# Shared mask products, spread stack loads and a direct path for the negated rows

## The diff under test

It has four parts. A maximum piece of two heads (up to 256 keys) on the diagonal gets one mask product over both heads' columns instead of one for each. In the score step both mask products come after both score products. The twelve loads of a stack, and the load of its two zero rows, are issued one in a step instead of all at one step, for groups 2 and 3. The negated rows go from `nmr` straight to `qs` in four transfers, instead of to DRAM (`sn`) in one and from there to `qs` in two; their order in `nmt` changes to fit, and ACT's wait for its buffer becomes a wait for these transfers.

```diff
@@
+STACK_PARTS = 12
@@
+            def stack_part(g, n, cols, landed):
+
+                if n == STACK_PARTS:
+                    sp.wait_ge(sz_out, 16)
+
+                    sp.dma_start(qs[g % 2][2 * KROWS:2 * KROWS + 2, :, :, :].bitcast(F32), sz).then_inc(landed, 16)
+                    return
+                b, e = n // 2 % 3, n % 2
+                rows = slice(KROWS * e + HD * b, KROWS * e + HD * b + HD)
+                if n < STACK_PARTS // 2:
+                    piece, base, into = (0, 0, 1)[b], 0, qs[g % 2][rows, :, e, cols]
+                else:
+                    piece, base, into = (0, 1, 0)[b], D, ks[g % 2][rows, :, cols]
+                src = sq[piece][base + 64 * g:base + 64 * g + 64, cols].rearrange("(s e d) n -> e d s n", s=2, e=2)
+                sp.dma_start(into.bitcast(F32), src[e]).then_inc(landed, 16)
+
             def load_stack(g, cols, landed):
...
+                for n in range(STACK_PARTS):
+                    stack_part(g, n, cols, landed)
@@
                     if kind == "neg":
 
                         sp.wait_ge(nr_ready, u + 1)
-                        sp.dma_start(sn[u], nmr[:, u % 2, :]).then_inc(nr_out[u % 2], 16)
-                        sp.wait_ge(nr_out[u % 2], 16 * (u // 2 + 1))
                         for e in range(2):
-                            sp.dma_start(qs[g % 2][2 * KROWS:2 * KROWS + 2, :, e, c * CH:(c + 1) * CH].bitcast(F32),
-                                         sn[u, 4 * e:4 * e + 4, :].rearrange("(a b) n -> a b n", a=2)).then_inc(nr_in[u % 4], 16)
+                            for n in range(2):
+                                rows2 = nmr[4 * e + 2 * n:4 * e + 2 * n + 2, u % 2, :]
+                                sp.dma_start(qs[g % 2][2 * KROWS:2 * KROWS + 2, n, e, c * CH:(c + 1) * CH].bitcast(F32), rows2).then_inc(nr_in[u % 4], 16)
                 for u in range(NU):
                     if s == UNIT_LAST[u] + 3:
...
-                        if u % NCH == NCH - 1 and g + 2 < NG:
-
-                            sp.wait_ge(av_done, UNIT_LAST[u] + 1)
-                            load_stack(g + 2, slice(0, T), stk_in[g % 2])
+                for g in range(2, NG):
+                    at = s - (UNIT_LAST[(g - 1) * NCH - 1] + 3)
+                    if at == 0:
+
+                        sp.wait_ge(av_done, UNIT_LAST[(g - 1) * NCH - 1] + 1)
+                    if 0 <= at <= STACK_PARTS:
+                        stack_part(g, at, slice(0, T), stk_in[g % 2])
@@
                 if u >= 2:
-                    act.wait_ge(nr_out[u % 2], 16 * (u // 2))
+                    act.wait_ge(nr_in[(u - 2) % 4], 64 * ((u - 2) // 4 + 1))
@@
-                dst = nmt[:, u % 2, :, :].rearrange("p r (e a s) -> p r e a s", e=2, a=2)
+                dst = nmt[:, u % 2, :, :].rearrange("p r (e s a) -> p r e a s", e=2, a=2)
@@
                 for n, pair in enumerate(pairs):
                     last = pe.matmul(bank[:, n * w:(n + 1) * w], qs[g % 2][:, pair, e, q0:q0 + P],
-                                     ks[g % 2][:, pair, k0:k0 + w], start=True, stop=not diagonal)
-                    if diagonal:
-                        last = pe.matmul(bank[:, (n + 1) * w - P:(n + 1) * w], identb[:, :], mmaxb[:, :],
-                                         start=False, stop=True)
+                                     ks[g % 2][:, pair, k0:k0 + w], start=n == 0, stop=not diagonal and n == len(pairs) - 1)
+                if diagonal:
+
+                    over = bank[:, 0:len(pairs) * w].rearrange("p (n k) -> p n k", k=w)[:, :, w - P:w]
+                    last = pe.matmul(over, identb[:, :], mmaxb[:, :].unsqueeze(1).broadcast_to([P, len(pairs), P]), start=False, stop=True)
                 last.then_inc(mx_ready, 1)
@@
+                diagonal = kb * P >= c * CH
                 for e in range(2):
-                    diagonal = kb * P >= c * CH
                     last = pe.matmul(st[pr][:, e, off:CH], ks[g % 2][:, pr, kb * P:(kb + 1) * P],
                                      qs[g % 2][:, pr, e, c * CH + off:(c + 1) * CH], start=True, stop=not diagonal)
-                    if diagonal:
+                if diagonal:
+
+                    for e in range(2):
                         last = pe.matmul(st[pr][:, e, off:off + P], identb[:, :], mstb[:, :], start=False, stop=True)
                 last.then_inc(st_ready, 1)
```

More of the change, by code:

```diff
@@ L452, in block_program @@
         nr_ready = sem("nr_ready")
-        nr_out = [sem(f"nr_out{i}") for i in range(2)]
         nr_in = [sem(f"nr_in{i}") for i in range(4)]
@@ L658, in step, with load_stack @@
                 sp.dma_start(sx[:, bass.ds(t, 1), :], xn[:, bass.ds(t, 1), :]).then_inc(sx_out, 16)
[L660 to L669, removed]
+            def stack_part(g, n, cols, landed):
+                if n == STACK_PARTS:
                     sp.wait_ge(sz_out, 16)
                     sp.dma_start(qs[g % 2][2 * KROWS:2 * KROWS + 2, :, :, :].bitcast(F32), sz).then_inc(landed, 16)
+                    return
[7 more added lines that the diff above has]
+                sp.dma_start(into.bitcast(F32), src[e]).then_inc(landed, 16)
+            def load_stack(g, cols, landed):
+                for n in range(STACK_PARTS):
+                    stack_part(g, n, cols, landed)
             def early():
@@ L794, in _ @@
             for i in range(4):
-                sp.wait_ge(nr_in[i], 32 * NU // 4)
+                sp.wait_ge(nr_in[i], 64 * NU // 4)
             sp.wait_ge(hb_fill, 16 * (HROWS // (8 * P)))
@@ L1833, in before_scores @@
                 if kb == 0:
-                    pe.wait_ge(nr_in[u % 4], 32 * (u // 4 + 1))
+                    pe.wait_ge(nr_in[u % 4], 64 * (u // 4 + 1))
             pe.matmul(o[:, :], zb[:, 0:P], zb[:, :], start=True, stop=True)
```

## The program it belongs to

```python
x = L0_attn_input_seq_embs
xn = _layernorm(x, axis=-1)
# second branch, its attention:
scores = jnp.einsum('bqhd,bkhd->bhqk', q, k) * HEAD_DIM ** (-0.5)
causal = jnp.tril(jnp.ones((S, S), bool))
scores = jnp.where(causal[None, None], scores, jnp.finfo(scores.dtype).min)
attn = jax.nn.softmax(scores, axis=-1)
ctx = jnp.einsum('bhqk,bkhd->bqhd', attn, v).reshape(B, S, N_HEADS * HEAD_DIM)
x = x + ctx @ wo
# then rms norm, router softmax, the top 2 of 8 experts, and the shared expert
```

## Where the time went without the edit

| | |
|---|---|
| median of 3 runs | 984.35 us (982.09 to 991.09) |
| the profiled execution | 986.73 us, span 984.9 us |
| granted TensorE clock, mean | 0.943 |
| PE matmul busy | 857.3 us (87%) |
| PE weight loads | 556.1 us (56%) |
| DVE busy | 663.0 us (67%) |
| ACT busy | 476.1 us (48%) |
| POOL busy | 542.2 us (55%) |
| transfers | 119.97 MB, mean 122 GB/s |

### Its profile

The page is one execution under the profiler, slowest core; times in us unless marked ns, Lnnn a source line. Parts: engine busy times, 40 slices in busy tenths (PEclk is TensorE's granted clock), DMA queues, the critical chain, the costliest instruction groups (busy, mean ns, idle before and its releaser), DMA issues.

```text
span 984.9 us, 16295 instructions
## 1 busy us (share of the span) xinstructions
PE 857.3 (87%) x5081; PEld 556.1 (56%) x5081; DVE 663.0 (67%) x1306; ACT 476.1 (48%) x781; POOL 542.2 (55%) x609
## 2 busy tenths in 40 slices
PE   4799489999999959989949898989999999999992
PEld 3577344454444434545424453545567888888882
DVE  7668299888878837888738794947533655566544
ACT  3445200555565535555525665665654534266650
POOL 7967360277757665867818678766212413334432
PEclk9899777999999979999979999999998998999997
DMA  6255998225254964332974322103259921233327
GB/s 216 97 201 197 211 151 98 68 58 132 83 152 103 130 168 113 91 98 80 158 143 119 95 70 71 65 18 109 103 200 238 244 59 44 74 89 103 101 64 256
DMA packets 97594, 119.97 MB, mean 122 GB/s; under 512 B 15399, under 2 KB 78954, under 8 KB 96362
## 3 DMA queue, kind: packets, MB, share of 16 engines
q1 hardware_dynamic: 94110, 110.58, 44.8%
q0 software_dynamic: 3408, 8.43, 2.5%
HBM read 57.92 MB, written 61.97 MB: 122 GB/s over the span
## 4 chain that ended last, share of the span: by engine, by line
PE 42%; issue 26%; POOL 20%; DVE 5%; DMA 4%; ACT 2%; SPq 1%; POOLq 0%; ACTq 0%; DVEq 0%
POOL qkp L911 7%; PE mx L1719 5%; PE st L1813 4%; PE o L1827 4%; POOL avp L948 3%; POOL avp L930 2%; DVE mxp L1360 2%; PE pg L1907 2%; POOL mraw L969 1%; PE pu L1896 1%; PE pg L1908 1%; PE pg L1909 1%; PE pg L1659 1%; PE pg L1661 1%; PE pg L1660 1%
## 5 line engine op out<-in xcount | busy, mean ns | idle before, releaser
L1360 DVE TENSOR_REDUCE mxp<-mx 128x1 f32<-128x512 f32 (+3 forms) x576 | 351.6, 654 | 128.7 <-PE mx L1719 94.7
L1149 ACT ACTIVATE pt<-st 128x1024 f32<-128x1024 f32 (+3 forms) x320 | 275.2, 893 | 175.5 <-PE st L1813 94.4
L1813 PE MATMUL st<-qs,ks 128*128 128x512 f32 (+3 forms) x640 | 210.6, 407 | 52.0 <-ACT pt L1149 37.5
L1719 PE MATMUL mx<-ks,qs 128*128 128x512 f32 (+3 forms) x640 | 249.4, 439 | 4.9 <-DVE mxp L1360 2.7
L1719 PEld LDWEIGHTS mx<-ks,qs 128*128 128x128 f32 x640 | 125.2, 203 | 132.3 <-DVE mxp L1360 104.4
L1813 PEld LDWEIGHTS st<-qs,ks 128*128 128x128 f32 x640 | 119.0, 198 | 83.9 <-ACT pt L1149 51.9
L1827 PE MATMUL o<-pt,v 128*17 128x512 f32 (+3 forms) x1280 | 150.3, 542 | 0.0
L911 POOL TENSOR_TENSOR qkp<-ain 128x256 f32<-128x256 f32 (+1 forms) x64 | 97.3, 1552 | 45.6 <-DMA ain<-sa 45.5
L930 POOL TENSOR_TENSOR avp<-aexp,ain 128x256 f32<-128x256 f32 (+1 forms) x64 | 79.9, 1280 | 73.2 <-ACT aexp L1186 73.2
L948 POOL TENSOR_TENSOR avp<-avp 128x128 f32<-128x128 f32 (+2 forms) x144 | 92.8, 676 | 0.0
L1036 POOL DMA_INDIRECT yrows<-xin,rows x39 | 38.3, 981 | 72.0 <-ACT xin L1238 72.0
(11 more groups left out here) (257 smaller groups left out, 1615.2 us busy)
## 6 DMA issues: line engine op xcount, KB each, us to landing
hrows<-pad SPq DMA_DIRECT2D x17, 1032.0 KB, 9.0
mraw<-wmoe SPq DMA_DIRECT2D x17, 384.0 KB, 3.9
wsp<-mhi SPq DMA_DIRECT2D x17, 384.0 KB, 6.3
wsp<-mraw SPq DMA_DIRECT2D x17, 384.0 KB, 6.3
sa<-asb SPq DMA_DIRECT2D x16, 384.0 KB, 3.1
ain<-sa SPq DMA_DIRECT2D x16, 384.0 KB, 3.3
rows<-hrows SPq DMA_DIRECT2D x39, 129.0 KB, 2.2
qs<-sq SPq DMA_DIRECT2D x18, 256.0 KB
```

The costliest lines, as they stand in the source:

```text
L1149: act.activation(pt[:, s % 2, pr, :, off:CH], st[pr][:, :, off:CH], ACT.Exp).then_inc(exped, 1)
L1360: dve.tensor_reduce(mxp[:, u % 2, r, pairs[0]:pairs[-1] + 1, e, k0 // CH], mx[BANK_AT["piece", i] % 3][:, 0:w * len(pairs)].rearrange("p ( ...
L1719: last = pe.matmul(bank[:, n * w:(n + 1) * w], qs[g % 2][:, pair, e, q0:q0 + P], ks[g % 2][:, pair, k0:k0 + w], start=True, stop=not diagonal)
L1813: last = pe.matmul(st[pr][:, e, off:CH], ks[g % 2][:, pr, kb * P:(kb + 1) * P], qs[g % 2][:, pr, e, c * CH + off:(c + 1) * CH], start=True ...
```

## Forecast, written ahead of the run

The prediction took the attention stage as bound by TensorE, busy nearly throughout except at two places. It summed 984.35 - 24.5 (stalls) - 3 (clock) - 1 (shorter trip) + 1 (late loads) = 957 us, range 944 to 970.

## Measured

Run time went down by 3.7%.

The changed kernel takes 946.68 us (median of 5 runs, 944.21 to 952.94) against 984.35 us before (also of 5 runs): ratio 0.9631, 95% interval 0.9581 to 0.968, or 36 us less by the ratio. The profiled execution has a span of 951.1 us at a mean granted clock of 0.954; before it was 984.9 us at 0.943.

The account below looks back on a forecast made before the run.

Parts of the forecast that it names:

- the masks: Maximum and score masks on TensorE: 64 of 256 maximum masks go, reordered score masks remove no instruction; both put at zero.
- The main cause: After the loads of stacks 2 and 3, thirteen loads issued at once delay the negated rows; the read follows 26.57 us after the store.
- the stalls: TensorE idle at two places, after the loads of stack 2 and stack 3; both expected to go, 24.5 us.
- the slow clock: TensorE comes back behind the two stalls at a granted clock of 0.50, 1.2 GHz; about 3 us to be won.
- the shorter trip: Negated rows make one trip instead of two; 1 us expected at the start.
- late transfers: Spread loads, 26.5 us of some 37, make other loads for ScalarE and GpSimd somewhat late; 1 us kept for it.
- The first stall: TensorE's idle time at the earlier boundary, claimed to come from scores of the next unit needing the negated rows.
- the price of a mask: Each removed maximum mask taken as 0.04 us to the next product's start; 64 x 0.04 = 2.6 us at most.

## Afterwards

### Why the prediction was right

The time came out 37.7 us lower where 27 us were forecast, inside the range but below the forecast by 10 us. Of these, 6 are the masks, which were put at zero; the two transfer parts gave 30 us where 27.5 were forecast, with an interval of 26 to 34.

**The main cause held.** Thirteen loads of a stack, 3.1 MB, left at once, and everything issued behind them on the same queue came 26 us late; TensorE stood still for about 12 us at each of two places. With the loads spread over steps and the rows on one trip, masks as before, the kernel took 956.28 us, 30 us less, and the two steps that held the stalls shrank from 16.0 us each to 2.67 and 1.93. The forecast was 24.5 us for the stalls, 3 for the slow clock behind them and 1 for the shorter trip, less 1 for late transfers; 27.4 us went in the two steps, and 1.1 us more in the step behind the first. That loads in front, and not the second trip, made the stalls was shown from both sides: spreading alone, with both trips kept, removed both stalls (step 49 from 16.0 to 3.2 us), while one trip with the burst kept left them at 13.6 and 12.9 us. The Trainium skill, "DMA: Bandwidth & Descriptors", section "Queues, rings and completion order", says that on each transfer engine descriptors are consumed in the order of the ring; the runs agree: a read issued right behind the thirteen loads landed 26.4 us later, where the same read took 3.9 us as a rule.

**The first stall had another reason than the one given.** The prediction said that scores of the next unit need the negated rows, and that this stopped TensorE at both places. At the second place it did. At the first, TensorE waited for ScalarE's exponentials, and ScalarE, in program order, for a slice of expert weights. The trace of before shows it (timeline):

```profile
350.17 0.43 SPq L770 DMA_DIRECT2D mraw<-wmoe  x1
...
354.10 0.84 ACT L1141 ACTIVATE mhi<-mraw 128x768 fp32r<-128x768 f32 x1 [14.51 <-DMA mraw<-wmoe]
...
355.48 0.47 PE L1813 MATMUL st<-qs,ks 128*128 128x128 f32 x1 [12.00 <-ACT pt L1149]
```

The read of `mraw` (expert weights) stood behind the read of the rows at 348.32, which waited for its store, which waited for the burst. And the rows were not its only hindrance: with the rows sent directly, and the queue never stopped by them, it still left only at 347.20, since the write-back of its own buffer also stood behind the burst. The rows themselves were wanted one step later, by the scores at 359.00. So the 12 us of the first stall were forecast with the right size and a partly wrong reason, and that the forecast survived is in part luck: the change took all these transfers out from behind the loads. A change that had saved only the rows would not have: with the burst moved two steps later, behind the rows but ahead of `mraw`, the kernel took 999.9 us, 14 us more than before, and ScalarE waited 27.3 us for `mraw`.

**The term for the late transfers was too small.** It was put at 1 us, by 26.5 us of loading in 37 us of steps. In fact the sync queue stood 11 us on a wait for GpSimd, with the transfer engines at a share of 0.12, then sent most of the loads within 10 us, and one issue took 14.4 us. The next read of expert weights came late again, and the step where ScalarE wanted it (step 58) took 8.9 us instead of 4.7; between the two boundaries the kernel gave back 4.6 us of its lead, and without the masks 8 us. With the first burst issued three steps late the stall at the first place was gone too, but 11 us came back at step 58, and the time was 983.6 us against 985.4. So the term was 5 to 8 us, not 1. About 3 us were won on the other side in the kernel without the masks, in the unit behind the second place, where the kernel before had suffered from the same delay. The rate in that term was also read wrongly: 3.1 MB in 26.57 us, 116 GB/s, counts loads that had begun 9 us before the wait (the first was issued at 471.22), and in the wait itself, 480.0 to 506.6, everything together moved at 109 GB/s.

**The masks were put at zero and gave 6 us.** With the masks alone the ratio was 0.9935 (0.9894 to 0.9976), and they made the same factor within the whole change. The prediction priced each removed maximum mask at the 0.04 us to the next start, and held that moving the score masks behind both products removes nothing, since no instruction goes. Neither holds, for the order has a price. Before, product, mask, product, mask, for 512 columns:

```profile
333.43 0.40 PE L1813 MATMUL st<-qs,ks 128*128 128x512 f32 x1
333.66 0.23 PE L1816 MATMUL st<-mstb,identb 128*128 128x128 bf16 x1
333.70 0.48 PE L1813 MATMUL st<-qs,ks 128*128 128x512 f32 x1
334.03 0.23 PE L1816 MATMUL st<-mstb,identb 128*128 128x128 bf16 x1
334.07 0.70 PE L1719 MATMUL mx<-ks,qs 128*128 128x512 f32 x2
```

After, product, product, mask, mask:

```profile
329.56 0.64 PE L1823 MATMUL st<-qs,ks 128*128 128x512 f32 x2
330.04 0.29 PE L1828 MATMUL st<-mstb,identb 128*128 128x128 bf16 x2
330.14 0.71 PE L1728 MATMUL mx<-ks,qs 128*128 128x512 f32 x2
```

From the first product to what follows the second mask it is 0.64 us before and 0.58 after, and 0.63 against 0.56 for the pair of the other heads. A product next behind a mask holds TensorE 0.33 us until its own mask starts, one behind another product 0.24; the two masks together cost 0.10 instead of 0.08. The same happens in a maximum piece of two heads, here for 256 columns, before:

```profile
341.40 0.36 PE L1719 MATMUL mx<-ks,qs 128*128 128x256 f32 x1
...
341.85 0.23 PE L1722 MATMUL mx<-mmaxb,identb 128*128 128x128 bf16 x1
```

and after:

```profile
337.13 0.48 PE L1728 MATMUL mx<-ks,qs 128*128 128x256 f32 x2
337.45 0.28 PE L1733 MATMUL mx<-mmaxb,identb 128*128 128x256 bf16 x1
```

From the first product to the last mask it is 0.45 us before and 0.32 after: a mask of 0.04 us is gone, and the second product no longer stands behind one. Over all such sequences without idle time (medians in us, from the first product to what follows the last mask; 32 of each in the kernel):

| | before | masks alone | changed kernel |
|---|---|---|---|
| score pair, 512 columns | 0.72 | 0.65 | 0.65 |
| score pair, 384 | 0.60 | 0.55 | 0.55 |
| score pair, 256 | 0.49 | 0.42 | 0.42 |
| score pair, 128 | 0.37 | 0.36 | 0.35 |
| maximum piece, 256 | 0.51 | 0.38 | 0.38 |
| maximum piece, 128 | 0.39 | 0.32 | 0.32 |

By these medians that adds up to an estimated 6.8 us for the score masks and 6.6 for the maximum masks, where the prediction had 0 and at most 2.6. The step that failed is thus the price of a mask, taken as the distance to the next start alone. Of these 13 us of TensorE's time 6 show in the time; where the others were hidden was not followed up, and neither part was run without the other. The Trainium skill, "TensorE: Matmul & The Clock Gate", section "Step-by-step: what each phase is for", says that the next weights are loaded while the running matmul streams. Our rows fit that, a weight load of 0.20 us being longer than a mask's 0.04; that this is the reason was not tried by itself.

**The clock.** About 3 us were expected behind the two stalls, where the granted clock was 0.50 (1.2 GHz). In the changed kernel both places run at 1.00. The first two steps of the first place lost 2.5 us beyond the 12.0 us wait, those of the second 1.5, against the kernel with the transfer parts alone. These 4 us hold the slow clock and the refilling of the pipeline together, so 3 us for the clock fits, but was not measured by itself.

### What to carry to other kernels

A burst of transfers on one queue is paid by the first transfer behind it that an engine needs in program order, and that includes the write-back that frees a buffer for the next read. List those transfers, with the step at which each is wanted, before moving the burst: moving it past one of them hands the stall to the next. Where loads are spread over steps, look also at what the queue waits for between them: a wait in program order bunches them again. And read the price of a small matmul from the distance of starts around it in both orders, since what it costs may lie in the product that follows.

### What the hardware showed that was not expected

Stack loads of 256 KB fill the transfer engines and move little: in the first 13 us behind the first burst of the kernel before, the engines' share was 1.04 at 118 GB/s. The same engines moved 292 GB/s at a share of 1.11 just behind the first stall, when other transfers ran.

An issue on the sync queue, 0.3 to 0.6 us as a rule, sometimes took 11 to 16 us behind unfinished stack loads (14.41 us after, 12.28 us with the first burst three steps later, 16.01 us with the burst two steps later). Then the queue itself stands, and even transfers that wait for nothing are late. The number outstanding is not enough to bring it about: in the kernel before, the thirteen loads and three stores left within 8 us at 0.3 to 0.5 us each. All seven issues of over 10 us in the attention stage of these runs came right behind a write of padding rows (`hrows<-pad`, 1032 KB). That this write is the reason was not tried.
